# Negated maxima written by ScalarE as four rows of Q, and K's copies queued ahead of the attention output's store on SyncE

## The chip, the cores and the metric

The kernel runs on one core of one Trainium2 chip. The metric is the device time of one execution in microseconds; the number of a kernel is the median over its runs. A profiled execution gives the trace, whose span is shorter than the device time by what lies around it.

## What is computed

A gated cross-attention block followed by a gated mixture of low-rank experts, for 16 batches of 100 tokens (width 256) that attend to 361 context rows each, with 16 heads of 16:

```python
x = x + tanh(g_xattn) * xattn(layernorm(x), ctx, ctx)      # 16 heads of 16
x = x + tanh(g_ffn)   * ffn(layernorm(x))                  # 8 experts, best 2, silu(h1) * h3

def xattn(query, key, value):
    Q, K, V = query @ Wq.T + bq, key @ Wk.T + bk, value @ Wv.T + bv      # then split into heads
    scores = softmax(einsum('bhsd,bhtd->bhst', Q, K) / sqrt(16), axis=-1)
    return (scores @ V) @ Wh.T + bh
```

The change touches the softmax of the attention: its maximum over the 361 context rows, per head and token.

## The kernel before, in words

The order of the work is written out by hand: each engine has its own program, and semaphores join them. The attention is a software pipeline over the batches: `body(i)`, for i from 0 to 14, does several things of several batches, and `last_step(15)` is the last. A step is counted here from the first product with V of one step (`pv_unit`, L1251) to that of the next.

In step i, TensorE makes the scores of batch i+1 (`s_head`, L1221: 16 heads into two banks), of which VectorE takes the negated maximum over the context, one column of `nmax` per head (`head`, L969). It also makes the scores of batch i a second time, transposed (`st_unit`, L1238: 12 units, three of context by four groups q of heads), whose exponential ScalarE takes (`expo`, L529), and K and V of batch i+2 (`k_part` L1191, `v_part` L1203). Then come the 12 products with V. Q and K are held as a high and a low part stacked on 96 partitions (`QS`, `KS`, three buffers each); partition 96 of `KS` is ones and partition 96 of `QS` holds the negated maxima, so the transposed scores come out with the maximum already taken off.

How the maxima get to partition 96: when eight heads are done, TensorE transposes eight columns of `nmax` (`row_turn`, L1226) into a bank, ScalarE copies the 8x100 block to `crow` (`row_copy`, L517), and ScalarE issues a DMA (`row_send`, L521) that lays the eight rows end to end on the one partition. `st_unit` waits for that DMA (semaphores `cr_a`, `cr_b`) before unit 0 and before unit 6. The first half of batch i+1 is copied after `expo(i, 6)` and sent after `expo(i, 9)`; the second half of batch i is copied and sent at the start of step i.

SyncE's queue, in a step: wait for the attention output `on` of batch i-1 (VectorE's `quotient`, L950), store it to `o_dram` (L279: 1,600 pieces of 64 bytes), then eight copies of the high part of K of batch i+2 from `kn` to `KS` (`k_stack`, L244), then wait for the store and load it back as rows (`xr`, L294), which TensorE transposes in the next step (`on_turn`, L1275). GpSimd's queue issues the copies of Q (L333), of the low part of K (L343) and of the context.

After the last products with V, TensorE goes on to the experts. Its first group needs the masked low-rank inputs `uth`, `utl` from VectorE (`first_u`, L889), which in `last_step` stand behind the weights of the two experts (`weights_of_two`, L874).

Of the kernel before, what the change touches and what calls it, by code (L numbers as in the profile page):

```python
# [26 lines left out]
UN = NQ * NT  # L27
VW = DH + 1
# [13 lines left out]
def program(nc, x, ctxT, g_x, g_f, wqT, bq, wkT, bk, wvT, bv, whT, bh,  # L42
            norm_w, w1T, w3T, w2T, agT, b1T, b3T, a2T, b2T, out):
    es = ExitStack()
    with es:
# [64 lines left out]
        KS[1] = sba("KS1", [97, 4, KT, TP], F32R)  # L110
        QS[1] = sba("QS1", [97, 4, 2, KT, S], F32R)
        kn = sba("kn", [128, 2, 2, KT, TP], F32R)
        for n in (2, 0):
            KS[n] = sba(f"KS{n}", [97, 4, KT, TP], F32R)
            QS[n] = sba(f"QS{n}", [97, 4, 2, KT, S], F32R)
# [8 lines left out]
        crow = sba("crow", [H // 2, 2, S], F32R)  # L124
# [59 lines left out]
        names = ("wq_in wk_in wv_in w_in sm_in cr_a cr_b exp_ok xo xi zero craw_ok ident_ok st0 st1 st2 st3 rstd_ok nmr_ok xb_ok xn_ok xn1_ok xnT_t xnT_ok ones va_ok "  # L184
# [41 lines left out]
        def _(sp):  # L226
# [10 lines left out]
            sp.wait_ge(m["ones"], 1)  # L237
            for n in range(1, 3):
                sp.dma_start(KS[n][96:97].rearrange("o g j t -> o (g j t)").bitcast(F32),
                             KS[0][96:97].rearrange("o g j t -> o (g j t)").bitcast(F32)).then_inc(ones_in, 16)  # L240
# [6 lines left out]
            def body(i):  # L247
# [29 lines left out]
                if has_o(i):  # L277
                    wait(sp, "dve_on", i)
                    sp.dma_start(o_dram[i - 1].rearrange("(h s) d -> s h d", h=H), on[:]).then_inc(m["xo"], 16)  # L279
# [5 lines left out]
                if has_k(i) and i >= 0:  # L285
                    for g in range(1, 4):
                        k_stack(i + 2, g)
                if i == 0:
                    sp.wait_ge(m["w_in"], 2 * 16)
                    sp.dma_start(xr[:], v_dram.rearrange("(r c) d -> r (c d)", c=H)).then_inc(m["xi"], 16)  # L290
# [164 lines left out]
        def _(act):  # L455
# [54 lines left out]
            def row_out(b, half):  # L510
                row_copy(b, half)
                row_send(b, half)
# [61 lines left out]
            row_out(0, 0)  # L574
            q_high(2, 1)
# [62 lines left out]
            def body(i):  # L638
# [5 lines left out]
                row_out(i, 1)  # L644
# [18 lines left out]
                row_copy(i + 1, 0)  # L663
                expo(i, 7)
                if has_k(i):
                    v_out(b, 1)
# [4 lines left out]
                row_send(i + 1, 0)  # L671
# [22 lines left out]
            def last_step(i):  # L694
                row_out(i, 1)
# [66 lines left out]
        def _(dve):  # L762
            nc.vector.memset(va[:, :, :, :, DH:VW], 1.0).then_inc(m["va_ok"], 1)
            nc.vector.memset(craw[:, :, :, T:TP], 0.0).then_inc(m["craw_ok"], 1)
            nc.vector.memset(KS[0][96:97].bitcast(F32), 1.0).then_inc(m["ones"], 1)
# [197 lines left out]
            def head(b, h):  # L963
# [4 lines left out]
                pos = h // 4 * 4 + h % 2 * 2 + h % 4 // 2  # L968
# [102 lines left out]
            def last_step(i):  # L1071
# [82 lines left out]
        def _(pe):  # L1154
# [552 lines left out]
```

## Time and profile before

| | us |
|---|---|
| three runs | 513.74, 514.85, 514.95 |
| median | 514.85 |
| the profiled execution | 514.34 |
| its span in the trace | 512.4 |

The profile counts an engine as busy only while an instruction of it runs; PE is TensorE's matmuls, PEld its weight loads (which overlap matmuls), DVE VectorE, ACT ScalarE, POOL GpSimd, SPq and ACTq the queues on which SyncE and ScalarE issue DMAs. An arrow in brackets names what ended an idle stretch, by the semaphores. Numbers such as L1238 are lines of the kernel before.

### The profile page before, as it was taken

Reading aid. Unit: us, or ns where it says so; the run is one execution under the profiler, and the core shown is the slowest. Engines: PE = TensorE matmul, PEld = TensorE weight load, DVE = VectorE, ACT = ScalarE, POOL = GpSimd, SP = SyncE. Lnnn points to the kernel's source line nnn. Section 1 sums busy time; section 2 is a strip of 40 time slices with the busy share of each in tenths; the row PEclk is TensorE's granted clock in tenths of the full one; section 3 lists DMA queues with packets and bytes.
Section 4 is the critical chain, followed back from the end, with each engine's and each line's share of the span. In section 5 each row is a group of like instructions: output and inputs, shape, how many; then the busy total and the mean of one; then the engine's idle time right before and its main releaser. Section 6 shows DMA issues by size and latency. Waiting matters only on the chain.

```text
span 512.4 us, 11752 instructions
## 1 busy us (share of the span) xinstructions
PE 488.6 (95%) x4350; PEld 455.9 (89%) x4350; DVE 358.7 (70%) x767; ACT 267.9 (52%) x584; POOL 283.2 (55%) x339
## 2 busy tenths in 40 slices
PE   7788999999999999999989999999999999999996
PEld 6657998989999998898769999899999999999994
DVE  6866786777787787887667769866486555855444
ACT  4456766666677666667676432444335343243331
POOL 5645565656566666552775446644377344854440
PEclk9989999999999999999999999999999999999999
DMA  6793786688777777554701000010000100001001
GB/s 201 177 285 95 206 219 149 140 176 192 179 171 171 173 164 159 117 121 98 205 17 18 0 1 1 1 32 2 1 0 2 33 1 1 0 2 33 0 1 32
DMA packets 51144, 45.83 MB, mean 89 GB/s; under 512 B 33935, under 2 KB 40115, under 8 KB 51088
## 3 DMA queue, kind: packets, MB, share of 16 engines
q1 hardware_dynamic: 41310, 23.18, 19.6%
q0 software_dynamic: 7504, 18.69, 15.1%
q10 hardware_dynamic: 2274, 3.21, 1.9%
q8 instruction: 35, 0.57, 0.5%
q14 instruction: 21, 0.17, 0.1%
HBM read 20.59 MB, written 6.66 MB: 53 GB/s over the span
## 4 chain that ended last, share of the span: by engine, by line
PE 77%; DMA 8%; DVE 7%; SPq 3%; issue 2%; ACT 2%; POOL 1%; ACTq 0%; DVEq 0%
PE bank L1360 13%; PE bank L1364 7%; PE bank L1221 6%; PE bank L1377 6%; PE bank L1412 6%; PE bank L1238 6%; PE bank L1251 5%; PE bank L1203 5%; DMA QS<-crow 4%; PE bank L1392 4%; PE bank L1191 3%; SPq L244 3%; DMA xr<-o_dram 2%; PE bank L1284 2%; PE bank L1395 2%
## 5 line engine op out<-in xcount | busy, mean ns | idle before, releaser
L969 DVE TENSOR_REDUCE nmax<-bank 100x1 f32<-100x361 f32 x256 | 130.5, 530 | 42.8 <-PE bank L1221 37.0
L419 POOL TENSOR_TENSOR awl<-hb,awh 128x400 fp32r<-128x400 f32 x63 | 70.2, 1115 | 109.1 <-ACT awh L627 109.1
L529 ACT ACTIVATE pt<-bank 120x400 f32<-120x400 f32 (+1 forms) x192 | 90.5, 503 | 28.5 <-PE bank L1238 14.8
L627 ACT ACTIVATE awh<-hb 128x400 fp32r<-128x400 f32 x64 | 34.5, 538 | 119.3 <-DVE hb L905 119.0
L1221 PE MATMUL bank<-KS,QS 96*100 96x362 f32 x256 | 87.2, 359 | 5.2 <-DVE nmax L969 4.6
L898 DVE TENSOR_TENSOR hb<-sil,bank 128x400 f32<-128x400 f32 x64 | 36.5, 570 | 72.3 <-PE bank L1377 38.0
L1238 PE MATMUL bank<-QS,KS 97*120 97x200 f32 (+1 forms) x384 | 67.5, 273 | 3.3 <-DMA QS<-crow 2.3
L328 POOL TENSOR_TENSOR cth<-craw,cth 128x724 fp32r<-128x724 f32 x16 | 27.7, 1730 | 66.5 <-ACT cth L475 58.5
L1238 PEld LDWEIGHTS bank<-QS,KS 97*120 97x120 f32 (+1 forms) x384 | 59.1, 184 | 6.0 <-DMA QS<-crow 3.7
L1221 PEld LDWEIGHTS bank<-KS,QS 96*100 96x100 f32 x256 | 41.6, 167 | 14.3 <-DVE nmax L969 7.4
L333 POOL DMA_DIRECT2D QS<-q_dram x90 | 46.1, 521 | 0.4 <-issue 0.2
L1203 PE MATMUL bank<-wkv,cth 128*120 128x256 f32 (+1 forms) x288 | 45.2, 286 | 0.0
L905 DVE TENSOR_TENSOR hb<-hb,wbT 128x400 f32<-128x400 f32 x64 | 42.9, 670 | 2.1
L1191 PE MATMUL bank<-cth,wkv 128*128 128x362 f32 x192 | 41.9, 330 | 1.0 <-POOL wkv L321 1.0
L343 POOL DMA_DIRECT2D KS<-kn x64 | 32.0, 510 | 19.4 <-DVE kn L812 10.2
L622 ACT ACTIVATE sil<-bank 128x400 f32<-128x400 f32 x64 | 31.6, 494 | 18.1 <-PE bank L1364 12.4
L1203 PEld LDWEIGHTS bank<-wkv,cth 128*120 128x120 f32 (+1 forms) x288 | 39.3, 183 | 0.3 <-issue 0.3
L1251 PE MATMUL bank<-pt,va 120*17 120x100 f32 (+1 forms) x1536 | 36.3, 249 | 0.0
L1251 PEld LDWEIGHTS bank<-pt,va 120*17 120x17 f32 (+1 forms) x1536 | 32.6, 97 | 3.9 <-issue 3.9
L423 POOL TENSOR_TENSOR awsl<-aws,awsh 128x400 fp32r<-128x400 f32 x31 | 35.0, 1129 | 0.0
L1191 PEld LDWEIGHTS bank<-cth,wkv 128*128 128x128 f32 x192 | 32.6, 190 | 1.7 <-POOL wkv L321 1.7
L506 ACT ACTIVATE va<-bank 120x256 f32<-120x256 f32 (+1 forms) x48 | 18.4, 382 | 8.3 <-PE bank L1203 8.2
(220 smaller groups left out, 1114.3 us busy)
## 6 DMA issues: line engine op xcount, KB each, us to landing
KS<-kn SPq DMA_DIRECT2D x128, 90.5 KB, 3.2
KS<-kn POOLq DMA_DIRECT2D x64, 90.5 KB, 3.6
craw<-ctxT POOLq DMA_DIRECT2D x14, 361.0 KB, 5.8
QS<-q_dram POOLq DMA_DIRECT2D x92, 50.0 KB, 4.1
q_dram<-qn ACTq DMA_DIRECT2D x4, 400.0 KB, 3.9
o_dram<-on SPq DMA_DIRECT2D x16, 100.0 KB
xr<-o_dram SPq DMA_DIRECT2D x16, 100.0 KB
y<-xs SPq DMA_DIRECT2D x8, 200.0 KB
```

Source lines behind the costliest of these rows:

```text
L333: pool.dma_start(QS[b % 3][row + DH * odd:row + DH * odd + DH, :, odd, :, :].rearrange("p g j s -> p g (j s)").bitcast(F32), src[odd]).the ...
L419: nc.gpsimd.tensor_tensor(awl[:, g % 2, slot], hb[:, slot], awh[:, g % 2, slot].bitcast(F32), ALU.subtract).then_inc(m["p_awl"], 1)
L529: nc.scalar.activation(pt[0:TW[t], u, :], pT[u % 3][0:TW[t], 0:CS], ACT.Exp, scale=float(DH) ** -0.5).then_inc(m["act_e"], 1)
L898: nc.vector.tensor_tensor(hb[:, slot], sil[:, slot], pU[1][:, 0:CS], ALU.mult).then_inc(m["d_hb"], 1)
L905: nc.vector.tensor_tensor(hb[:, slot], hb[:, slot], wbT[g // FT % 2][:, slot], ALU.mult).then_inc(m["d_aw"], 1)
L969: nc.vector.tensor_reduce(nmax[:, pos:pos + 1], pS[h % 2][0:S, 0:T], AX.X, ALU.max, negate=True).then_inc(m["dve_s"], 1)
L1191: last = mm(pP[(1, 0)[j]][:, 0:TP], wkv[:, 0, hw, k, j * 128:(j + 1) * 128], cth[:, b % 2, hc, k, :], start=p == 0, stop=p == 5)
L1203: last = mm(bank[0:TW[t], 0:D], cth[:, b % 2, hc, k, T0[t]:T0[t] + TW[t]], wkv[:, 1, hw, k, :], start=p == 0, stop=p == 5)
L1221: mm(pS[h % 2][0:S, 0:TP], QS[b % 3][0:96, g, h % 2, j, :], KS[b % 3][0:96, g, j, :], start=True, stop=True).then_inc(m["pe_s"], 1)
L1238: last = mm(pT[u % 3][0:TW[t], j * 2 * S:(j + 1) * 2 * S], KS[b % 3][:, q, j, T0[t]:T0[t] + TW[t]], QS[b % 3][:, q, :, j, :], start=True, ...
L1251: last = mm(pO[32 * g:32 * g + VW, q * S:(q + 1) * S], va[0:TW[t], b % 3, t, 4 * q + g, :], pt[0:TW[t], u, g * S:(g + 1) * S], start=t == ...
L1360: mm(pU[a][:, 0:CS], up_w[a][hw][:, j, fs], tt[hc][c % 2][:, j, :], start=t + j == 0, stop=False)
```

## The change

The negated maxima go to `QS` without a DMA. `KS` and `QS` get 100 partitions in place of 97, and partitions 96 to 99 of `KS` are a 0/1 pattern: partition 96+r is one where r equals twice the parity of the group plus the pair. `QS` holds there, for each group, the four rows of its half, and the 0/1 rows pick the right one. TensorE transposes four columns twice per half (even and odd heads), and ScalarE copies from PSUM straight to the four partitions of `QS`, one copy of 4x400 per group: four per batch in place of two copies of 8x100 and two DMAs. `st_unit` waits for the copy of its own group.

On SyncE the eight copies of K stand ahead of the store of `on`. On TensorE `on_turn` stands after units 9 and 10 in place of before head 11. In VectorE's last step `weights_of_two(0)` stands after `first_sum`. VectorE writes the 0/1 pattern at the start by four copies from the identity, in place of a memset.

```diff
-            nc.vector.memset(KS[0][96:97].bitcast(F32), 1.0).then_inc(m["ones"], 1)
+            dve.wait_ge(m["ident_ok"], 2)
+            for g in range(4):
+                nc.vector.tensor_copy(KS[0][96:96 + MR, g],
+                                      spread(ident[96:96 + MR, 96 + g % 2 * KT:96 + g % 2 * KT + KT].rearrange("p (j o) -> p j o", o=1), 2, TP)).then_inc(m["ones"], 1)
...
-            def row_copy(b, half):
-                act.wait_ge(m["pe_cT"], 2 * b + half + 1)
-                wait(act, ("cr_a", "cr_b")[half], 16 * b)
-                nc.scalar.activation(crow[:, half, :], row_bank(b, half)[0:H // 2, 0:S], ACT.Copy).then_inc(m["act_c"], 1)
-
-            def row_send(b, half):
-                act.wait_ge(m["act_c"], 2 * b + half + 1)
-                act.dma_start(QS[b % 3][96:97, 2 * half:2 * half + 2, :, :, :].rearrange("o a b c d -> o (a b c d)").bitcast(F32),
-                              crow[:, half, :].bitcast(F32)).then_inc(m[("cr_a", "cr_b")[half]], 16)
+            def row_out(b, g):
+                act.wait_ge(m["pe_cT"], 2 * b + g // 2 + 1)
+                if b < 3:
+                    act.wait_ge(m["zero"], b + 1)
+                rows = row_bank(b, g // 2)[0:MR, 0:2 * S].rearrange("p (o h s) -> p o h s", o=2, h=1)
+                nc.scalar.activation(QS[b % 3][96:96 + MR, g], spread(rows, 2, KT), ACT.Copy).then_inc(m["act_c"], 1)
...
-                pos = h // 4 * 4 + h % 2 * 2 + h % 4 // 2
+                pos = h // 8 * 8 + h % 2 * MR + h % 8 // 2
...
-                nc.tensor.transpose(row_bank(b, half)[0:H // 2, 0:S], nmax[:, 8 * half:8 * half + 8],
-                                    ident[0:S, 0:S]).then_inc(m["pe_cT"], 1)
+                for odd in range(2):
+                    at = 8 * half + MR * odd
+                    last = nc.tensor.transpose(row_bank(b, half)[0:MR, odd * S:(odd + 1) * S], nmax[:, at:at + MR], ident[0:S, 0:S])
+                last.then_inc(m["pe_cT"], 1)
...
-                if u == 0:
-                    wait(pe, "cr_a", 16 * (b + 1))
-                if u == UN // 2:
-                    wait(pe, "cr_b", 16 * (b + 1))
+                if t == 0:
+                    pe.wait_ge(m["act_c"], 4 * b + q + 1)
...
                 turned_o(i)
-                weights_of_two(0)
                 first_u(0, 0)
                 first_u(0, 1)
                 first_sum(i)
+                weights_of_two(0)
```

SyncE's queue, the first two steps in which `on` is stored (L279 and, in the change, L287 are the store, L244 the eight copies of K, L294 the load back):

```order
-L279 DMA o_dram<-on 100x16x16
 L244 DMA KS<-kn 32x724 x8
+L287 DMA o_dram<-on 100x16x16
 L294 DMA xr<-o_dram 100x256
-L279 DMA o_dram<-on 100x16x16
 L244 DMA KS<-kn 32x724 x8
+L287 DMA o_dram<-on 100x16x16
 L294 DMA xr<-o_dram 100x256
```

The store moved from ahead of the eight copies to behind them, directly ahead of the load that waits for it.

ScalarE, the middle of a step, before (the exponentials of units 6 to 11, the copy of the maxima, its DMA, and V's evictions):

```order
L529 ACTIVATE pt<-bank 121x400
L517 ACTIVATE crow<-bank 8x100
L529 ACTIVATE pt<-bank 120x400
L506 ACTIVATE va<-bank 120x16x16
L529 ACTIVATE pt<-bank 120x400
L529 ACTIVATE pt<-bank 121x400
L521 DMA QS<-crow 1x8x100
L529 ACTIVATE pt<-bank 120x400 x2
L506 ACTIVATE va<-bank 120x16x16
```

The same in the change:

```order
L522 ACTIVATE pt<-bank 121x400
L522 ACTIVATE pt<-bank 120x400
L515 ACTIVATE QS<-bank 4x400 x2
L506 ACTIVATE va<-bank 120x16x16
L522 ACTIVATE pt<-bank 120x400
L522 ACTIVATE pt<-bank 121x400
L522 ACTIVATE pt<-bank 120x400 x2
L506 ACTIVATE va<-bank 120x16x16
```

The DMA is gone, and two copies of 400 elements per partition stand one exponential later than the one of 100 did, ahead of V's second eviction.

TensorE, the same stretch, before (from the transpose of the maxima to V's last part):

```order
L1226 MATMUL bank<-ident,nmax 8x100
L1203 MATMUL bank<-wkv,cth 120x256 x3
L1221 MATMUL bank<-KS,QS 100x362
L1203 MATMUL bank<-wkv,cth 120x256 x3
L1275 MATMUL bank<-ident,xr 128x100 x2
L1221 MATMUL bank<-KS,QS 100x362
L1238 MATMUL bank<-QS,KS 121x200 x2
L1238 MATMUL bank<-QS,KS 120x200 x2
L1221 MATMUL bank<-KS,QS 100x362
L1203 MATMUL bank<-wkv,cth 120x256 x6
```

The same in the change:

```order
L1227 MATMUL bank<-ident,nmax 4x100 x2
L1202 MATMUL bank<-wkv,cth 120x256 x3
L1220 MATMUL bank<-KS,QS 100x362
L1202 MATMUL bank<-wkv,cth 120x256 x3
L1220 MATMUL bank<-KS,QS 100x362
L1237 MATMUL bank<-QS,KS 121x200 x2
L1237 MATMUL bank<-QS,KS 120x200 x2
L1274 MATMUL bank<-ident,xr 128x100 x2
L1220 MATMUL bank<-KS,QS 100x362
L1202 MATMUL bank<-wkv,cth 120x256 x6
```

One transpose more stands at the top, and the two transposes of `xr` stand three rows later.

## Rows read from the trace of the kernel before

**Rows 1.** Page, part 1: TensorE's busy us, share of the span, instructions.

```profile
PE 488.6 (95%) x4350; PEld 455.9 (89%) x4350; DVE 358.7 (70%) x767; ACT 267.9 (52%) x584; POOL 283.2 (55%) x339
```

**Rows 2.** Step: length, busy PE, PEld, DVE, ACT, POOL (count), clock, DMA share, GB/s.

```profile
96.31:110.85 14.54, 13.77 (x179) 12.70 (x178) 10.69 (x25) 9.24 (x22) 8.94 (x14) 1.00 0.81 173
152.27:165.61 13.34, 13.34 (x179) 12.66 (x178) 10.69 (x25) 9.04 (x22) 8.78 (x14) 1.00 0.79 172
193.28:207.33 14.05, 13.53 (x179) 12.66 (x178) 10.70 (x25) 9.15 (x22) 8.78 (x14) 1.00 0.79 160
```

**Rows 3.** Waits of TensorE's weight loads, whole span: us, times, longest.

```profile
PEld bank L1238 <- DMA QS<-crow: 3.7, 6, 0.8
PEld bank L1275 <- issue: 1.4, 2, 0.7
```

**Rows 4.** Timeline, step from 68.70 us: ScalarE's issue; a weight load (start us, us; idle before).

```profile
71.71 0.63 ACTq L521 DMA_DIRECT2D QS<-crow  x1
77.49 0.29 PEld L1238 LDWEIGHTS bank<-QS,KS 97*121 97x121 f32 x2 [0.72 <-DMA QS<-crow]
```

**Rows 5.** Chain that ended last, in order of time: start us, us, what.

```profile
71.71 5.74 DMA QS<-crow
101.05 6.37 DMA xr<-o_dram
```

**Rows 6.** Timeline of SyncE's queue: merged issues, and one of them alone.

```profile
49.27 5.82 SPq L244 DMA_DIRECT2D KS<-kn  x8
91.78 9.17 SPq L244 DMA_DIRECT2D KS<-kn  x8
161.22 7.98 SPq L244 DMA_DIRECT2D KS<-kn  x8
169.30 0.47 SPq L294 DMA_DIRECT2D xr<-o_dram  x1
91.78 2.75 SPq L244 DMA_DIRECT2D KS<-kn  x1
```

**Rows 7.** Timeline of ScalarE, step from 152.27 us.

```profile
155.00 0.24 ACT L517 ACTIVATE crow<-bank 8x100 fp32r<-8x100 f32 x1
158.11 0.56 ACT L500 ACTIVATE kn<-bank,bks 128x362 fp32r<-128x362 f32 x1
158.57 1.84 ACT L529 ACTIVATE pt<-bank 120x400 f32<-120x400 f32 x4
162.52 0.39 ACT L506 ACTIVATE va<-bank 120x256 f32<-120x256 f32 x1 [0.27 <-PE bank L1203]
```

**Rows 8.** Waits of SyncE's queue, whole span: us, times, longest.

```profile
SPq L294 <- DMA o_dram<-on: 4.8, 2, 2.7
```

**Rows 9.** Timeline of TensorE, step from 152.27 us (transposes, V projection).

```profile
161.34 0.25 PE L1226 MATMUL bank<-ident,nmax 100*8 100x100 f32 x1
161.37 0.59 PE L1203 MATMUL bank<-wkv,cth 128*120 128x256 f32 x3
162.32 0.34 PE L1275 MATMUL bank<-ident,xr 100*128 100x100 f32 x2
163.24 0.88 PE L1203 MATMUL bank<-wkv,cth 128*120 128x256 f32 x6
```

**Rows 10.** Timeline of TensorE, step from 234.98 us and the step after.

```profile
244.50 0.51 PE L1302 MATMUL bank<-ident,tx 100*128 100x100 f32 x4
266.34 0.45 PE L1364 MATMUL bank<-uth,b1sh 128*128 128x400 f32 x1 [1.12 <-DVE utl L889]
```

**Rows 11.** Timeline of VectorE: the start, and the last two steps.

```profile
10.14 0.54 DVE L773 CAST cth<-craw 128x724 fp32r<-128x724 f32 x1 [2.01 <-DMA craw<-ctxT]
246.63 0.63 DVE L846 SCALAR_TENSOR_TENSOR ttl<-bank,nw,tth 128x400 fp32r<-128x400 f32 x1 [0.45 <-ACT tth L607]
260.92 1.06 DVE L874 TENSOR_SCALAR wbT<-bank 128x400 f32<-128x400 f32 x2 [0.91 <-PE bank L1343]
261.90 1.78 DVE L889 TENSOR_TENSOR uth<-uTh,mk 128x800 fp32r<-128x800 f32 x1
```

More of the change, by code:

```diff
@@ L27 @@
 UN = NQ * NT
+MR = 2 * KT
 VW = DH + 1
@@ L109, in program @@
         KS, QS = [None] * 3, [None] * 3
-        KS[1] = sba("KS1", [97, 4, KT, TP], F32R)
-        QS[1] = sba("QS1", [97, 4, 2, KT, S], F32R)
+        KS[1] = sba("KS1", [96 + MR, 4, KT, TP], F32R)
+        QS[1] = sba("QS1", [96 + MR, 4, 2, KT, S], F32R)
         kn = sba("kn", [128, 2, 2, KT, TP], F32R)
         for n in (2, 0):
-            KS[n] = sba(f"KS{n}", [97, 4, KT, TP], F32R)
-            QS[n] = sba(f"QS{n}", [97, 4, 2, KT, S], F32R)
+            KS[n] = sba(f"KS{n}", [96 + MR, 4, KT, TP], F32R)
+            QS[n] = sba(f"QS{n}", [96 + MR, 4, 2, KT, S], F32R)
         va = sba("va", [121, 3, NT, H, VW])
@@ L182, in program @@
                        (a2[:, fs], a2h[:, fs], a2l[:, fs]), (w2[:, fs], w2h[:, fs], w2l[:, fs])]
[L184 removed]
+        names = ("wq_in wk_in wv_in w_in sm_in exp_ok xo xi zero craw_ok ident_ok st0 st1 st2 st3 rstd_ok nmr_ok xb_ok xn_ok xn1_ok xnT_t xnT_ok ones va_ok "
                  "q_mm q_h q_l tg_ok bh_ok tbh_ok wkv_h wkv_l ctx_ha ctx_h ctx_l pe_k act_kh dve_kl pe_v act_v "
@@ L236, in _ @@
             x_load(3)
-            sp.wait_ge(m["ones"], 1)
+            sp.wait_ge(m["ones"], 4)
             for n in range(1, 3):
-                sp.dma_start(KS[n][96:97].rearrange("o g j t -> o (g j t)").bitcast(F32),
-                             KS[0][96:97].rearrange("o g j t -> o (g j t)").bitcast(F32)).then_inc(ones_in, 16)
+                sp.dma_start(KS[n][96:96 + MR].rearrange("o g j t -> o (g j t)").bitcast(F32),
+                             KS[0][96:96 + MR].rearrange("o g j t -> o (g j t)").bitcast(F32)).then_inc(ones_in, 16)
             def k_stack(b, g):
@@ L276, in body @@
                     sp.dma_start(wh[:], whT).then_inc(m["w_in"], 16)
-                if has_o(i):
-                    wait(sp, "dve_on", i)
-                    sp.dma_start(o_dram[i - 1].rearrange("(h s) d -> s h d", h=H), on[:]).then_inc(m["xo"], 16)
                 if has_k(i) and i >= 0:
@@ L287, in body @@
                         k_stack(i + 2, g)
+                if has_o(i):
+                    wait(sp, "dve_on", i)
+                    sp.dma_start(o_dram[i - 1].rearrange("(h s) d -> s h d", h=H), on[:]).then_inc(m["xo"], 16)
                 if i == 0:
@@ L574, in _ @@
             row_out(0, 0)
+            row_out(0, 1)
             q_high(2, 1)
@@ L643, in body @@
                     nc.scalar.activation(osb[:].rearrange("p q s -> p (q s)"), pO[:, 0:CS], ACT.Copy).then_inc(m["act_o"], 1)
-                row_out(i, 1)
+                row_out(i, 2)
+                row_out(i, 3)
                 expo(i, 0)
@@ L662, in body @@
                 expo(i, 6)
-                row_copy(i + 1, 0)
                 expo(i, 7)
+                row_out(i + 1, 0)
+                row_out(i + 1, 1)
                 if has_k(i):
@@ L694, in last_step @@
             def last_step(i):
-                row_out(i, 1)
+                row_out(i, 2)
+                row_out(i, 3)
                 expo(i, 0)
@@ L1258, in o_turn @@
                 else:
-                    wait(pe, "act_c", min(2 * i + 1, 2 * B))
+                    wait(pe, "act_c", min(4 * i + 2, 4 * B))
                     wait(pe, "dve_x1", i - 2)
@@ L1267, in on_turn @@
                 if has_s(i):
-                    wait(pe, "act_c", 2 * i + 3)
+                    pe.wait_ge(m["act_c"], 4 * i + 6)
                 elif has_o(i):
@@ L1292, in token_turn @@
                     if j == 0:
-                        pe.wait_ge(m["act_c"], 2 * (B - 1))
+                        pe.wait_ge(m["act_c"], 4 * (B - 1))
                     else:
@@ L1323, in u_proj @@
                     elif a:
-                        pe.wait_ge(m["act_c"], 2 * B)
+                        pe.wait_ge(m["act_c"], 4 * B)
                     for t, (hw, hc) in enumerate(TERMS):
@@ L1500, in _ @@
             s_head(0, 11)
-            pe.wait_ge(m["act_c"], 1)
+            pe.wait_ge(m["act_c"], 2)
             v_proj(1, 1)
@@ L1520, in body @@
                 wait(pe, "act_v", min(NT * (i + 2), NT * B))
-                wait(pe, "act_c", 2 * i)
+                wait(pe, "act_c", 4 * i)
                 row_turn(i, 1)
@@ L1527, in body @@
                         pe.wait_ge(m["tbh_ok"], 1)
-                    pe.wait_ge(m["act_c"], 2 * i + 1)
+                    pe.wait_ge(m["act_c"], 4 * i + 2)
                     wait(pe, "dve_x1", i - 2)
@@ L1537, in body @@
                 if has_k(i):
-                    pe.wait_ge(m["act_c"], 2 * i + 2)
+                    pe.wait_ge(m["act_c"], 4 * i + 4)
                     k_part(b, 1, 0, 3)
@@ L1574, in body @@
                     v_part(b, 1, 3, 6)
-                if has_y(i):
-                    on_turn(i)
                 s_head(i + 1, 11)
@@ L1581, in body @@
                 st_unit(i, 10)
+                if has_y(i):
+                    on_turn(i)
                 s_head(i + 1, 12)
@@ L1597, in last_step @@
                 pe.wait_ge(m["act_v"], NT * B)
-                pe.wait_ge(m["act_c"], 2 * i)
+                pe.wait_ge(m["act_c"], 4 * i)
                 row_turn(i, 1)
```

5 lines of the change are left out of this document (removed).

## The prediction

> **What bounds the kernel now.** I began with the page's busy times: TensorE's matmuls cover 95% of the span [rows 1], so only its own work or its idle time can be won. Next I cut the attention into its 14 steps and asked for busy time by step [rows 2]. The granted clock is 1.00, the upper of the two levels, in all three rows shown. The reader is to see that a step is not a constant: one without any stall takes 13.34 us, with TensorE busy for all of it, while others take 14.05 and 14.54. VectorE is busy for 10.7 us of a step, ScalarE for 9.0 to 9.2 and GpSimd for 8.8 to 8.9, so all three have slack. The excess over 13.34 is therefore waiting, and the table of waits says for what: the weight loads of the transposed scores (L1238) waited six times, 3.7 us together, for the DMA of the maxima, and those of `xr` (L1275) twice, 1.4 us [rows 3]. The sizes agree with the steps: the step at 193.28 us is 0.71 longer than the clean one and holds one wait for `xr` of 0.7.
>
> Why the DMA is late: in the step from 68.70 us ScalarE issues it at 71.71, and the weight load goes at 77.49 after 0.72 us of idle [rows 4]. The chain shows 5.74 us from issue to landing [rows 5], for 3.1 KB. The `xr` stall has another story: on the chain its load takes 6.37 us [rows 5], and it was issued only after the eight copies of K, which in that step took 9.17 us of SyncE's queue [rows 6]. Of these the first alone took 2.75 us [rows 6], standing directly behind the store with its 1,600 small pieces; in the first step, where no store stands ahead, all eight took 5.82 [rows 6].
>
> **The change, part by part.** The sum is made against the profiled execution, 514.34 us, which is 0.5 below the median of 514.85.
>
> *The DMA of the maxima goes.* The unit that waited now needs only ScalarE's copy, made at the start of the step, some 5 us before unit 6. Six waits: **-3.7 us**. What is late next at that place? In the step from 152.27 us the same order ran without a wait, in 13.34 us [rows 2], so nothing else binds there within the 0.7 to be won.
>
> *K ahead of the store.* ScalarE finishes the high part of K at 158.11+0.56 = 158.67 [rows 7]; the eight copies, with no store ahead, end 5.82 later [rows 6], at 164.5. The store goes then. Its landing was waited for twice, at most 2.7 us [rows 8], in the late steps where no copies of K run; that gives 167.3. The load is issued in 0.47 [rows 6] and lands, if it takes as long as the slowest one, 6.37 later [rows 5], at 174.1. The transposes of `xr` stood at 162.32 [rows 9], so they are due at 162.32+13.34 = 175.7 in the next step, and a little later in the new order. The load is in time by 1.6 us or more, so both waits go: **-1.4 us**. The move of `on_turn` itself adds no work. K lands earlier than before, and nothing waited for it.
>
> *Transposes.* 32 more on TensorE, which is full. Bounds: the matmul behind the present one starts 0.03 us after it (161.34 to 161.37) [rows 9]; four transposes with 128 stationary columns take 0.51 where one takes 0.25, so (0.51-0.25)/3 = 0.09 each [rows 9, 10]. These have four columns, between the two; I take 0.06. 32 x 0.06 = **+1.9 us** (1.0 to 2.9).
>
> *ScalarE's copies.* Four exponentials of 400 elements take 1.84 us, 0.46 each [rows 7]; so four copies are 1.84 a batch, where two copies of 0.24 [rows 7] and two issues of 0.63 [rows 4] were 1.74. At the start of a step the first exponential is as late as before. In the middle, two copies follow the transposes (161.34+0.06+0.25 = 161.65) and end at 162.57; V's eviction of 0.39 [rows 7] then ends at 162.96, and the V part that needs the bank starts at 163.24 [rows 9], 163.30 with the transpose added. So it is hidden, with 0.3 us to spare. One place is not: in the step from 234.98 us VectorE stood 0.45 us for ScalarE's eviction of the tokens at 246.63 [rows 11], and the last scores of that step wait for VectorE. Two copies of 0.46 replace one of 0.24 and an issue of 0.63 that may have run beside an exponential: between 0.05 and 0.68 later; **+0.4 us**.
>
> The row of ScalarE, 0.46 us for 400 elements, differs from a rule. The Trainium skill (ScalarE: Activation LUTs, Rules for kernel authors) budgets about 0.3 us per instruction and 0.83 ns per element, an estimate of 0.63 us for such a copy. By it the four copies would be 2.5 us a batch, the token term +0.7, and the sum 0.3 us less of a gain.
>
> *VectorE in the last step.* The weights of the experts (1.06 us, after 0.91 of waiting) go behind `uth`, `utl` [rows 11]. TensorE stood 1.12 us for `utl` [rows 10]; the two products can start at least 1.06 us and up to 1.97 earlier than 261.90 [rows 11]. Part could be lost to GpSimd's products running at the same time, so between 0 and -1.4; I take **-1.1 us**. The weights now come after the first sum, some 5 us before their first use.
>
> *The 0/1 pattern.* Four copies of 724 elements on VectorE; one cast of that size took 0.54 us, and stood 2.01 us waiting for the context [rows 11]. Even all of 4 x 0.54 = 2.2 us, without the memset that it replaces, is almost covered by that wait. Its cover is the context's load. **0**.
>
> Sum: -3.7 - 1.4 + 1.9 + 0.4 - 1.1 = -3.9 us, so 510.4 for an execution such as the profiled one, and with the 0.5 to the median **510.9 us**.
>
> **The rivals.** *R1: ScalarE takes the DMA's place.* The margin of 0.34 us in the middle of the step is used up if a copy to four partitions takes 0.63 in place of 0.46; each 0.1 beyond costs two copies x 13 steps = 2.6 us. At 0.75 each, 3.1 us of the gain are gone: 514.0. For it: a copy to partitions 96 to 99 is nowhere in the trace, and the eviction already stands behind the transposes. Against: exponentials of the same length, also out of PSUM, take 0.46. The Trainium skill's budget of 0.63 (same section) is just the point where R1 begins; the trace speaks against it so far.
>
> *R2: the store becomes SyncE's bound, and it is slower.* Before, eight copies of K lay between the store and the wait for it; now SyncE stands still until it has landed, behind eight copies that are still on their way. A step of SyncE is copies + landing + 0.47 of load issue. If the copies stay at the 7.98 us of the clean step [rows 6], because the 16 DMA engines are 79% busy [rows 2] and not because of the store, then a landing of more than 5.0 us makes SyncE's step longer than 13.4, `xr` comes late, and TensorE stops at `on_turn` in every step. At 5.74, the longest landing of a small transfer in the rows [rows 5], that is 14.2 us, 0.75 too long, x 12 steps = +9.0; the 1.4 of `xr` isn't won: 510.9+1.4+9.0 = 521. With copies at 5.82 it would need a landing of over 7.1. Against it: 5.82 where no store stands ahead, and the 2.75 of the first copy behind a store. The Trainium skill (DMA: Bandwidth & Descriptors, Rules for kernel authors) says to issue a DMA early, compute, and wait for its semaphore late; this change does the reverse with the store. By that rule R2 is the case to fear; no row here shows a store behind copies.
>
> *R3: the waits only change places.* TensorE arrives 0.7 us earlier at heads whose maxima VectorE hasn't taken, or the second transposes cost 0.09 and the tail gives nothing: 514.85 - 3.7 - 1.4 + 2.9 + 0.7 + some 0.7 of new waits = 514.0, no change. Against it: VectorE has 2.6 us of slack in a step [rows 2].
>
> **How the numbers follow.** About 0.3%, 1.5 us, is what a measurement of this kernel can tell from no change. The forecast has 0.70, all of it faster than 513.3; its own range is 508.8 (transposes at 0.03, tail at -1.4, tokens at 0.05, and an execution as fast as the lowest of the three runs) to 513. R1 and R3 have 0.09 each, both within 0.3%; R2 has 0.12, slower. The range leaves out R2 and a little of the forecast's lower end: 508.6 to 514.4.
>
> **What would show it.** Right: no wait of L1237 (the transposed scores' new line) for a DMA; the clean steps all between 13.3 and 13.6 us; the eight copies near 5.8 us; the load of `xr` landing well ahead of `on_turn`; the experts' first group without a wait for `utl`. Wrong: copies to `QS` above 0.6 us with V's last part waiting for ScalarE (R1); SyncE's queue waiting for the store over 5 us, with TensorE idle before `on_turn` (R2); waits of the scores for VectorE's maxima that grow by several us (R3).

## The result and the profile after

| | before | after |
|---|---|---|
| median of 40 runs each, us | 513.09 | 515.65 |
| lowest to highest, us | 508.99 to 515.57 | 514.40 to 517.10 |
| profiled execution, us | 514.34 | 515.01 |
| its span, us | 512.4 | 513.2 |

The changed kernel is slower: ratio 1.0046 [1.0035, 1.0057], 2.6 us by the medians. The forecast of 510.9 is missed on the other side of no change, and 515.65 lies 1.25 above the top of the range. Two things in the table matter for the reading. Before's runs spread over 6.6 us and after's over 2.7. And the execution of before that was profiled was 1.25 us above its median, so the waits read from it may have been larger than usual; its trace is the only one of that kernel.

The line of the products with V divides an execution into a start, the 15 steps, and the rest. This is that line of the changed kernel, then that of before (count, ns min/median/max, start of the first and of the last, shapes):

```profile
L1250 PE MATMUL bank<-pt,va x1536: 247/248/262, 59.7 to 265.6; 120*17 120x100 f32 x128, 121*17 121x100 f32 x64
```

```profile
L1251 PE MATMUL bank<-pt,va x1536: 247/248/262, 55.4 to 263.7; 120*17 120x100 f32 x128, 121*17 121x100 f32 x64
```

The start grew by 4.3 us; the stretch of the steps went from 208.3 to 205.9, **-2.4**; the rest from 512.4-263.7 = 248.7 to 513.2-265.6 = 247.6, **-1.1**. So the steps and the experts gained 3.5, close to what the sum said, and the start took more than all of it.

The start, in the changed kernel's timeline of VectorE and GpSimd (start us, us; a single copy of the pattern, the group of four, the memsets of `QS`, the first and second of which took 1.43):

```profile
1.50 5.83 DVE L763 CAST KS<-ident 4x724 fp32r<-4x724 f32 x4 [0.38 <-POOL ident L312]
...
1.50 3.18 DVE L763 CAST KS<-ident 4x724 fp32r<-4x724 f32 x1 [0.38 <-POOL ident L312]
...
4.60 1.84 DVE L763 CAST KS<-ident 4x724 fp32r<-4x724 f32 x1
...
6.37 0.52 DVE L763 CAST KS<-ident 4x724 fp32r<-4x724 f32 x1
...
1.49 1.43 POOL L317 MEMSET QS<- 100x1600 f32 x1
...
4.24 1.82 POOL L317 MEMSET QS<- 100x1600 f32 x1
...
7.74 1.40 DVE L779 BATCH_NORM_STATS2 stats<-xs 100x6 f32<-100x256 f32 x4
```

The same place before (GpSimd's three memsets as one group, VectorE's memset of the ones, the first statistics):

```profile
1.50 4.17 POOL L317 MEMSET QS<- 97x1600 f32 x3
...
1.80 2.47 DVE L765 MEMSET KS<- 1x2896 f32 x1 [0.68 <-issue]
...
4.68 1.41 DVE L780 BATCH_NORM_STATS2 stats<-xs 100x6 f32<-100x256 f32 x4
```

A copy of 724 elements takes 0.52 us once GpSimd is done, at 6.06. The first one started with GpSimd's first memset and ended only behind the second, at 4.68; the third memset, caught by it, took 1.82 in place of 1.43; the second copy then stood until the third memset was over. The first statistics of the layer norm started at 7.74, where before's started at 4.68. Before's own memset on VectorE, 2.47 us long, ran beside GpSimd's without delaying them (1.43 each).

The Trainium skill (SBUF — State Buffer, Who interferes with whom) says that a copy on VectorE in a two-port mode and a GpSimd instruction exclude each other for a whole instruction, whichever started first going on, while a VectorE instruction outside these modes with at most one SBUF input runs beside GpSimd. The traces agree on both points: 3.18 us for the copy that started last, and in the trace of before a memset of VectorE that began at 1.80, within GpSimd's first, and ended at 4.27, within its last. No view names the mode in which an instruction ran; that the copies ran in a two-port mode is inferred from how they waited.

TensorE behind it, in the changed kernel and then before:

```profile
11.24 1.60 PE L1166 MATMUL bank<-ident,xn 100*128 100x100 f32 x8 [3.33 <-DVE xn L797]
13.52 4.56 PE L1177 MATMUL bank<-xnT,wq 128*128 128x400 f32 x8 [0.69 <-ACT xnT L479]
```

```profile
8.18 0.92 PE L1167 MATMUL bank<-ident,xn 100*128 100x100 f32 x8 [0.49 <-DVE xn L798]
9.82 2.92 PE L1178 MATMUL bank<-xnT,wq 128*128 128x400 f32 x8 [0.72 <-ACT xnT L479]
```

And its clock, two stretches of the changed kernel and the second of them before (length, busy PE, PEld, DVE, ACT, POOL with counts, granted clock, DMA share, GB/s):

```profile
8.00:12.00 4.00, 0.76 (x5) 0.76 (x6) 3.22 (x14) 1.30 (x3) 0.28 (x1) 0.75 0.75 217
12.00:18.00 6.00, 5.31 (x15) 3.01 (x14) 2.04 (x10) 2.63 (x5) 3.93 (x3) 0.60 0.42 125
```

```profile
12.00:18.00 6.00, 4.98 (x33) 4.29 (x31) 5.38 (x17) 2.87 (x7) 2.96 (x3) 1.00 0.54 172
```

TensorE stood 3.33 us for the first normalised tokens, its clock was at the lower level (1.2 GHz) from about 10 to 17 us, the transposes of the tokens took 1.60 us and the eight products of the first Q 4.56; in before's trace the clock was 1.00 from 8 to 18 us, the wait 0.49, and the two took 0.92 and 2.92. So to the delay of 3.06 (7.74-4.68) the slower clock added 0.7 and 1.6; a wait of 1.02 for the weights of K and V, which before had next, was covered by that, and 4.3 was left. Both traces have one more stretch at the lower level in the start (30.0 to 33.5 before, 33.5 to 37.5 after), which takes no part in the difference.

The steps. First the step that answers to the clean one of [rows 2], then the two transposes [rows 9], the copies of ScalarE by shape (busy us, mean ns), and SyncE's queue in that step [rows 6]:

```profile
154.23:167.73 13.50, 13.50 (x181) 12.82 (x180) 10.84 (x25) 10.29 (x24) 8.77 (x14) 1.00 0.74 171
```

```profile
163.38 0.33 PE L1227 MATMUL bank<-ident,nmax 100*4 100x100 f32 x2
163.50 0.59 PE L1202 MATMUL bank<-wkv,cth 128*120 128x256 f32 x3
```

```profile
L515 ACT ACTIVATE QS<-bank 4x400 fp32r<-4x400 f32 x64 | 28.0, 483 | 3.9 <-PE bank L1227 3.2
```

```profile
160.81 5.48 SPq L244 DMA_DIRECT2D KS<-kn  x8
166.33 0.52 SPq L287 DMA_DIRECT2D o_dram<-on  x1
170.24 0.29 SPq L294 DMA_DIRECT2D xr<-o_dram  x1
```

A clean step is 13.50 against 13.34, so two transposes more cost 0.16, 0.08 each. ScalarE's copies take 0.48. The eight copies of K take 5.5 in place of 8, and the load of `xr` follows the store at 3.9 us. In TensorE's waits there is none for a DMA of the maxima and none for `xr`. What is new there:

```profile
PEld bank L1166 <- DVE xn L797: 4.3, 2, 3.6
PEld bank L1237 <- ACT pt L522: 1.6, 2, 0.9
```

The second was one wait of 0.92 before; the new one, 0.68 at 247.68, is in the step of `body(14)`, the last before `last_step`, where ScalarE's copies now stand ahead of an exponential. That step took 13.73 in place of 13.12.

### The profile page after: what moved, and what is told of

Same layout as the page of the kernel before. It is cut to its first block, busy times and chain, and to the rows that moved or that the text cites. A ratio compares the mean times of both kernels' runs of the same rounds, so it can differ in the third digit from the quotient of the medians.

```text
span 513.2 us, 11833 instructions
## 1 busy us (share of the span) xinstructions
PE 491.9 (96%) x4382; PEld 459.9 (90%) x4382; DVE 363.0 (71%) x770; ACT 287.3 (56%) x616; POOL 282.8 (55%) x339
## 4 chain that ended last, share of the span: by engine, by line
PE 87%; DVE 7%; ACT 2%; issue 2%; DVEq 0%; POOL 0%; ACTq 0%; POOLq 0%
PE bank L1359 13%; PE bank L1220 8%; PE bank L1237 7%; PE bank L1202 7%; PE bank L1363 7%; PE bank L1376 6%; PE bank L1411 6%; PE bank L1250 6%; PE bank L1190 6%; PE bank L1391 4%; PE bank L1177 3%; PE bank L1283 3%; PE bank L1394 2%; PE bank L1326 2%; DVE nmax L968 1%
## 5 line engine op out<-in xcount | busy, mean ns | idle before, releaser
L968 DVE TENSOR_REDUCE nmax<-bank 100x1 f32<-100x361 f32 x256 | 131.1, 529 | 37.5 <-PE bank L1220 31.5
L522 ACT ACTIVATE pt<-bank 120x400 f32<-120x400 f32 (+1 forms) x192 | 87.6, 507 | 12.7 <-PE bank L1237 11.6
L1237 PE MATMUL bank<-QS,KS 100*120 100x200 f32 (+1 forms) x384 | 66.9, 272 | 1.4 <-ACT pt L522 1.4
L1237 PEld LDWEIGHTS bank<-QS,KS 100*120 100x120 f32 (+1 forms) x384 | 59.1, 184 | 2.3 <-ACT pt L522 1.6
L515 ACT ACTIVATE QS<-bank 4x400 fp32r<-4x400 f32 x64 | 28.0, 483 | 3.9 <-PE bank L1227 3.2
## 6 DMA issues: line engine op xcount, KB each, us to landing
KS<-kn SPq DMA_DIRECT2D x128, 90.5 KB, 3.2
KS<-kn POOLq DMA_DIRECT2D x64, 90.5 KB, 3.4
```

Source lines behind the costliest of these rows:

```text
L522: nc.scalar.activation(pt[0:TW[t], u, :], pT[u % 3][0:TW[t], 0:CS], ACT.Exp, scale=float(DH) ** -0.5).then_inc(m["act_e"], 1)
L968: nc.vector.tensor_reduce(nmax[:, pos:pos + 1], pS[h % 2][0:S, 0:T], AX.X, ALU.max, negate=True).then_inc(m["dve_s"], 1)
L1237: last = mm(pT[u % 3][0:TW[t], j * 2 * S:(j + 1) * 2 * S], KS[b % 3][:, q, j, T0[t]:T0[t] + TW[t]], QS[b % 3][:, q, :, j, :], start=True, ...
```

## The experiments

The theory from the traces: VectorE's copies of the pattern, held by GpSimd's memsets, and the clock that fell behind them cost all that was lost, and the steps are as forecast. Rivals: the copies are slow by themselves, or the start is late for another reason. The first three runs test that; the later ones take the steps apart. All comparisons are with before's runs on the same chip. "First V", "steps" and "rest" below are from the line of the products with V of each trace, as above.

| run | median, us | ratio to before | first V | steps | rest |
|---|---|---|---|---|---|
| e1_pattern_late | 513.06 | 1.0017 [0.9990, 1.0043] | 57.2 | 205.8 | 247.6 |
| e2_pool_waits | 513.74 | 1.0014 [0.9982, 1.0046] | 58.5 | 205.8 | 247.7 |
| e3_warm | 514.58 | 1.0032 [1.0002, 1.0061] | 60.8 | 205.8 | 247.7 |
| e4_rows_alone | 519.91 | 1.0145 [1.0101, 1.0190] | 57.1 | 212.2 | 248.5 |
| e5_sync_alone | 509.78 | 0.9941 [0.9913, 0.9968] | 54.4 | 204.0 | 248.6 |
| e6_weights_back | 512.27 | 0.9981 [0.9958, 1.0004] | 55.7 | 205.8 | 248.5 |
| e7_transposes_twice | 516.82 | 1.0072 [1.0042, 1.0102] | 56.1 | 211.8 | 247.1 |
| e9_rows_of_k_later | 512.04 | 0.9985 [0.9957, 1.0013] | 55.6 | 205.8 | 247.7 |
| e10_sync_and_weights | 508.36 | 0.9898 [0.9857, 0.9939] | 54.4 | 204.3 | 247.6 |
| e11_store_later_only | 508.58 | 0.9902 [0.9866, 0.9938] | 52.8 | 205.2 | 248.6 |
| e12_turn_later_only | 512.21 | 0.9961 [0.9931, 0.9991] | 55.9 | 207.7 | 248.5 |
| e13_after_rows_of_k_later | 515.40 | 1.0039 [1.0012, 1.0065] | 60.5 | 205.8 | 247.7 |

Before and e5, e10, e11 and e12 have the same start in the program; their first V lies between 52.8 and 55.9, so single starts differ by up to 3 us. Part of that is the clock: every trace but e11's has a stretch at the lower level between 25 and 40 us, and four products with Wq at 29.4 us took 1.58 in e11 and 2.60 in e5. The rest repeats to some tenths, and so do the steps of the kernels with the four rows; with the DMA of the maxima and the new order on SyncE they lie between 204.0 and 205.2. The steps of e4 and e7 each hold a stretch at the lower clock that the others don't have (249.5 to 253.5 and 263.0 to 266.5).

### The start

**e1: the copies behind the second batch's normalisation.**

```diff
-            dve.wait_ge(m["ident_ok"], 2)
-            for g in range(4):
-                nc.vector.tensor_copy(KS[0][96:96 + MR, g], ...)
...
             normed(0, 2)
+            dve.wait_ge(m["ident_ok"], 2)
+            for g in range(4):
+                nc.vector.tensor_copy(KS[0][96:96 + MR, g], ...)
             ctx_high(0)
```

> The change with VectorE's four copies of the 0/1 pattern placed later: behind the first two normalized batches, ahead of the cast of the context, where VectorE stood idle for 2 us in the kernel before. Theory T: the change lost 4.3 us before the first product with V (59.72 us against 55.38), because the copies ran beside GpSimd's clearing of QS and held up VectorE's first statistics by 3.1 us, and because TensorE's clock then fell; the rest of the change gained some 3.5 us. T expects copies of about 0.5 us each, the first product with V at 55 to 56 us and 515.65 - 4.3 = 511.3 us, some 1.8 below the 513.09 of the kernel before. Rival U: a copy whose source repeats one element is slow wherever it stands (1.5 us each): then 5.8 us stand where 2 are hidden, the first product comes at about 59 us, and the time is 515.

The four copies, with GpSimd's memsets over, and the first statistics:

```profile
4.91 1.41 DVE L775 BATCH_NORM_STATS2 stats<-xs 100x6 f32<-100x256 f32 x4 [2.98 <-DMA xs<-x]
...
8.39 1.88 DVE L977 CAST KS<-ident 4x724 fp32r<-4x724 f32 x4
```

The clock of the same trace:

```profile
12.00:18.00 6.00, 5.05 (x32) 4.26 (x32) 5.51 (x19) 2.88 (x7) 3.12 (x3) 1.00 0.56 153
```

Together 1.88 us where they took 5.83. The clock is 1.00 again and Q's first products take 2.92. First V came at 57.2, 2.5 earlier than in the changed kernel, and the median fell from 515.65 to 513.06 (the ratio to before from 1.0046 to 1.0017). That is not all that T asked for, 55 to 56 and 511.3; e9 looks at what was left. Also seen: without the copies VectorE waits 2.98 us for `x` at the start. There was a cover at their old place, enough for four copies of 0.5 us.

**e2: the copies stay, GpSimd's memsets wait for them** (`pool.wait_ge(m["ones"], 4)` ahead of the memsets).

> The change as it is, but GpSimd clears QS only when VectorE's four copies are done. T: the copies take 0.52 us each, as the last of them did in the changed kernel when GpSimd was through, end at 3.6 us in place of 7.3, and the start is as in the kernel before: 511.3 us. U: the copies still take 5.8 us together, and the time stays at 515 to 516.

```profile
1.51 1.88 DVE L764 CAST KS<-ident 4x724 fp32r<-4x724 f32 x4 [0.38 <-POOL ident L312]
```

At the same place and with the same operands the four now take 1.88, so the 3.18 and 1.84 came from the overlap with GpSimd. The 511.3 was missed all the same (513.74), and first V came at 58.5. GpSimd's memsets, now 2 us later, held another instruction of VectorE, which took 0.17 before:

```profile
6.14 1.50 DVE L787 TENSOR_SCALAR rv<-mv 100x4 f32<-100x4 f32 x1
```

It ended at 7.64, as the last memset did (7.63). The load of Q was late as well, 5.46 us behind its store in place of 4.57, and this trace has two stretches at the lower clock between 25 and 37 us in place of one.

**e3: 54 warm-up transposes on TensorE in place of 34**, to keep the clock up until the late tokens.

> The change as it is, with 54 in place of 34 transposes of the identity on TensorE at the start, so that TensorE has work until the first normalized batch comes. T says that 3.1 of the 4.3 us are VectorE's delay and that the first products with Wq (4.56 us in place of 2.92) took 1.6 more because the granted clock fell to its lower level after TensorE's idle time. T expects a clock of 1.00 from 12 to 18 us, products with Wq in 2.9 us, the first product with V at about 58.1 us and 514.0 us. If the clock falls for another reason, the time stays at 515.65.

```profile
12.00:18.00 6.00, 5.32 (x12) 2.73 (x10) 1.99 (x11) 2.54 (x5) 3.98 (x3) 0.50 0.40 120
```

Missed: the transposes were over at 9.35, the tokens' transposes followed at 11.30, and from 12 to 18 us the clock was at the lower level. Nothing was won at the start. So in the traces the share of the clock in the 4.3 us could not be taken away by itself; it is read from durations (1.60 against 0.92 and 4.56 against 2.92, 2.3 us, of which 1.0 met a wait that before had anyway).

The times say more. For every execution the granted clock, averaged over its span, is on record. Of e3's twelve, one had 0.999 and took 511.40 us; seven had 0.992 or 0.993 and took 514.23 to 514.80; four had 0.989 or 0.990 and took 515.78 to 516.15. Of e2's, two had 0.999 and took 511.08 and 511.47, and eight had 0.992 and took 512.38 to 514.63. The changed kernel never had more than 0.992 in its 40; those at 0.992 took 514.40 to 514.58, all the others 515.01 or more, while before's executions lie at 0.996 in the middle and reach 1.0. In e3 the copies are at their slow place, and still the one execution whose clock stayed up was 2.8 us faster than the next. That makes the clock's share about as large as the whole loss of 2.6 against before. It is not shown by a trace, since none of that execution is kept.

**e9: e1, and the two copies of the pattern to the other K buffers issued later.** In e1 TensorE waited 1.93 us for Q's load at the first scores. Ahead of the first store of Q on SyncE stood the transfers `KS<-KS`, now 45.2 KB each in place of 11.3. e9 issues them after the load of `wh`.

```diff
-            sp.wait_ge(m["ones"], 4)
-            for n in range(1, 3):
-                sp.dma_start(KS[n][96:96 + MR]..., KS[0][96:96 + MR]...).then_inc(ones_in, 16)
...
                     sp.dma_start(wh[:], whT).then_inc(m["w_in"], 16)
+                    sp.wait_ge(m["ones"], 4)
+                    for n in range(1, 3):
+                        sp.dma_start(KS[n][96:96 + MR]..., KS[0][96:96 + MR]...).then_inc(ones_in, 16)
```

> The changed kernel with the four pattern copies behind the second batch's normalisation (as in e1_pattern_late) and with the two copies of the pattern into the other K buffers issued on SyncE only after the load of wh, so that they no longer stand ahead of the first store of Q. Theory W (these two transfers, four pieces of 11.6 KB each, slow the first store of Q behind them): from the store's issue to the issue of the Q loads about 4.6 us, as before, in place of e1's 6.25; no wait of 1.9 us at the first scores; first product with V at 55.4 to 56.0 in place of 57.19; time about 511.3, faster than the kernel before by 1.0 to 2.5. Rival (the start scatters from one execution to the next, whatever stands ahead of the store): first product with V still near 57 and time about 513, the same as before.

SyncE's queue in e1, and in e9:

```profile
13.64 2.30 SPq L251 DMA_DIRECT2D q_dram<-qn  x2
...
19.89 2.84 SPq L259 DMA_DIRECT2D QS<-q_dram  x4
```

```profile
13.13 2.21 SPq L247 DMA_DIRECT2D q_dram<-qn  x2
...
17.61 2.02 SPq L255 DMA_DIRECT2D QS<-q_dram  x4
```

From the store to the load 4.48 us, as before the change (17.97-13.40 = 4.57), in place of 6.25; first V at 55.6, and 55.7 and 56.1 in the two other kernels with this edit. The expected time of 511.3 was not quite reached, and the ratio's interval holds 1. The edit also has a price: the moved transfers come late for their first use, and a weight load of the scores waits 1.08 us for them at 44.73 (e6: 1.24, e13: 1.09). **e13** makes the same edit in the changed kernel itself, where the store comes long after those transfers:

> The changed kernel, pattern copies at their place at the start, with only the two copies into the other K buffers issued after the load of wh. Theory W (these two transfers matter only where the first store of Q comes right behind them; here it comes 8.8 us later): the time stays at the changed kernel's 515.6, first product with V near 59.7. Rival (they cost by something else, such as SyncE's queue time): about 1 us less, 514.6, as from e1_pattern_late to e9_rows_of_k_later.

515.40: nothing, as the theory has it. The size of the effect is within the scatter of single starts, so it is supported, not shown; whether it is the size of the transfers or their place ahead of the store was not tried.

### The steps

**e7: e9 with each half's transposes done twice** (`for odd in (0, 1, 0, 1)`).

> e9_rows_of_k_later with each half's two transposes of the maxima done twice, 64 more in all. Theory (a step is TensorE's own time, and a transpose costs what the change's steps rose by, 0.08 us): clean steps 13.82 in place of 13.50, and the time 64 x 0.08 = 5.1 us above e9_rows_of_k_later. Rival (a transpose costs 0.03 to 0.06 and the rest of the 0.16 per step comes from elsewhere, such as another order at the banks): 2 to 4 us above, steps 13.62 to 13.75.

A clean step of e7 and one of e9:

```profile
155.47:169.32 13.85, 13.85 (x185) 13.17 (x184) 10.84 (x24) 10.30 (x24) 8.77 (x15) 1.00 0.67 164
```

```profile
152.50:166.00 13.50, 13.50 (x182) 12.81 (x180) 10.83 (x24) 10.29 (x24) 8.78 (x15) 1.00 0.71 168
```

Four transposes more cost 0.35, **0.09 each**, and 64 of them 4.78 us by the medians, 0.075 each. The theory holds: the 0.16 us that a step grew is the two transposes.

**e4: the maxima by ScalarE alone**, with SyncE's order, `on_turn` and the weights as before (the pattern late, as in e1).

```diff
                 if has_k(i):
                     v_part(b, 1, 3, 6)
+                if has_y(i):
+                    on_turn(i)
                 s_head(i + 1, 11)
...
                 st_unit(i, 10)
-                if has_y(i):
-                    on_turn(i)
```

> The maxima as four rows alone, with the pattern written late; SyncE's order, the place of on_turn and the experts' weights are as in the kernel before. By the terms of the trace: no wait for the DMA of the maxima (-3.7 us in the profiled execution), 32 transposes at 0.08 (+2.6), the tokens (+0.4): -0.7 against the kernel before, not to be told from no change; the two waits for xr and the wait for utl of 1.1 us stay. A rival in which the DMA of the maxima also slowed the other transfers expects 2 us or more below the kernel before.

```profile
PEld bank L1274 <- ACT QS L515: 7.2, 14, 1.4
```

Far off: at its old place `on_turn` waits in every step for ScalarE's two row copies (`pe.wait_ge(m["act_c"], 4 * i + 6)`), which end later than the one short copy did. So the move of `on_turn` adds no work, but the rows cannot do without it: these waits are 7.2 us in all. (By the medians e4 is 6.9 above e1, 519.91 against 513.06, but e1 also has SyncE's order and the weights.) What the rows do with `on_turn` moved and SyncE's order as before was not run.

**e5: SyncE's order and `on_turn`'s place alone**, on the kernel before; then each of the two by itself, **e11** the order, **e12** the place. The diff is that of the order; `on_turn` moves the other way than in e4's diff.

```diff
-                if has_o(i):
-                    wait(sp, "dve_on", i)
-                    sp.dma_start(o_dram[i - 1]..., on[:]).then_inc(m["xo"], 16)
                 if has_k(i) and i >= 0:
...
+                if has_o(i):
+                    wait(sp, "dve_on", i)
+                    sp.dma_start(o_dram[i - 1]..., on[:]).then_inc(m["xo"], 16)
                 if i == 0:
```

> The kernel before (maxima by DMA, row of ones) with only SyncE's K copies ahead of the store of the attention output, and on_turn at the change's place. Theory (the two parts are nearly independent, this one worth the two waits for xr, 1.4 us): the eight copies of K take 5.4 to 6.0, no wait for xr, the waits for the DMA of the maxima stay at about six, time about 1.0 to 1.5 below the kernel before. Rival (the DMA of the maxima lands later with the K copies earlier in the same queue hardware, or on_turn's new place costs): waits for the maxima grow, and the time is the same or above.

> The kernel before with only SyncE's copies of K ahead of the store; on_turn at its old place. Theory (the gain of e5_sync_alone is SyncE's: K copies behind no store land early, and the DMAs of the maxima behind them are late less often): waits for the DMA of the maxima three or fewer, eight copies of K in 5.0 to 6.0, time 509.5 to 510.8. Rival (the place of on_turn makes the gain, because xr is now late at the old place): waits for xr of 0.5 us or more in most steps, time 513 or above.

> The kernel before with only on_turn at the change's place, behind units 9 and 10. Theory (on_turn's place is worth at most the two waits for xr and half of an on_turn that waits for ScalarE): time 0 to 1.4 below the kernel before, the eight copies of K still 8 to 9 us, five or six waits for the DMA of the maxima. Rival (on_turn's place makes the gain of e5_sync_alone): about 510.

TensorE's waits for the DMA of the maxima in the three, e5, e11 and e12:

```profile
PEld bank L1238 <- DMA QS<-crow: 1.7, 3, 1.0
```

```profile
PEld bank L1238 <- DMA QS<-crow: 2.9, 4, 1.1
```

```profile
PEld bank L1238 <- DMA QS<-crow: 5.2, 6, 1.6
```

SyncE's copies of K in a middle step of e11, and of e12:

```profile
154.19 5.60 SPq L244 DMA_DIRECT2D KS<-kn  x8
```

```profile
148.60 8.12 SPq L244 DMA_DIRECT2D KS<-kn  x8
```

e5 gained more than the 1.0 to 1.5 us expected, 3.4 by the medians, with three waits in place of about six. The order alone makes the kernel faster by 3.2 to 6.9 us (the ratio's interval), and with the old place of `on_turn` nothing waits for `xr`. The size is flattered by the clock, the gain is not made by it: at a granted clock of 0.999 or 1.0 e11's three executions took 507.98 to 509.00 and before's five on that chip 511.03 to 512.24. The place alone gives at most 3.5 us and leaves both the slow copies of K and the six waits. With the order the waits for the maxima are fewer and shorter in sum, 1.7 to 2.9 us where they are 3.7 and 5.2 with the store ahead of the copies of K. Why the DMA's landing depends on that was not followed further.

**e6: e9 with the weights of the experts back**, and **e10: e5 with the weights moved.** The diff is e10's; e6's is its reverse.

```diff
                 turned_o(i)
-                weights_of_two(0)
                 first_u(0, 0)
                 first_u(0, 1)
                 first_sum(i)
+                weights_of_two(0)
```

> e9_rows_of_k_later with the weights of the experts back in their old place, ahead of the two halves of u. Theory: the wait for utl of about 1.1 us comes back and the time is 1.1 above e9_rows_of_k_later (about 512.4). Rival (the products of the experts are bound by something else a little later): the wait comes back, but the time moves by less than 0.4.

> e5_sync_alone with the weights of the experts behind the first sum, as in the change; the maxima stay a row brought by DMA. Theory (what is good in the change is SyncE's order and the weights; the rows of ScalarE and the pattern cost): the wait for utl goes, time 0.3 to 1.1 below e5_sync_alone, about 509.1, and faster than both kernels of the case. Rival (the wait for utl only moves on): the same as e5_sync_alone, 509.8.

The wait that the move takes away, in e6:

```profile
PEld bank L1363 <- DVE utl L884: 1.5, 1, 1.5
```

In every trace the rest is 248.5 to 248.7 with the weights in the old place and 247.1 to 247.7 in the new one, so by the traces the move is worth some 1.0 us. By the times it isn't shown: the medians of e6 and e9 are 0.2 apart, as the rival had it, with intervals that overlap. e10 has the lowest median of the study, 508.36, ahead of both kernels of the case; e11 and it can't be told apart by their times. e9 has all that e10 has and the four rows with their pattern besides: 0.9985 [0.9957, 1.0013] of before against 0.9898 [0.9857, 0.9939]. So beside the new order the rows cost time.

## Why the prediction was wrong

**The step that failed is "The 0/1 pattern ... 0".** It priced a copy at 0.54 us by a cast that ran while GpSimd stood idle (before, from 5.67 to 10.76 us) [rows 11], and named the wait for the context as cover. The copies do not stand there but at the very start, beside GpSimd's memsets, where the four took 5.83 us. The cover at that place was the landing of `x`, at 4.3 to 4.9 us in e2 and e1, and it would have hidden copies of 0.5. Priced at what it did in this trace the term is +4.3: 3.06 of late statistics, and 1.3 that TensorE's clock, for which the sum had no term, added behind them (by e3's one execution at 0.999 the clock's share is larger; the split stays open). Moving the copies gave 2.6 back by the medians (e1), and 1.0 more came with e9, from another comparison.

**The rest of the sum held against the profiled execution.** Steps and last step -2.4 against -3.7-1.4+1.9+0.4 = -2.8; the weights -1.1 against -1.1. In detail:

- *Transposes*: 0.08 to 0.09 each, not 0.06, so 2.6 to 2.9 in place of 1.9. That is the upper bound of the prediction, the row of the 128-column transposes [rows 10]: with four stationary columns a transpose cost about what it cost there with 128. The term was 0.7 to 1.0 too small, and that the steps came out near the sum all the same is partly luck.
- *ScalarE's copies*: 0.48, near 0.46; R1 did not come. The Trainium skill's budget (ScalarE: Activation LUTs, Rules for kernel authors), an estimate of 0.63 for 400 elements, is given there for an instruction whose bias is a pointer operand. These copies name no bias, so it was no estimate for them. The +0.4 taken for one late place came out as a wait of 0.7 more for an exponential (1.6 against 0.9), at another place than the tokens named.
- *K ahead of the store*: copies 5.5 against 5.82, the store's landing 3.9 us where the prediction took 2.7 from a place without copies, still in time: no wait for `xr`. R2 needed copies that stay at 8 us; they didn't.
- *The DMA's waits, -3.7, were not the rows' alone to win.* With SyncE's order they are 1.7 to 2.9 anyway (e5, e10, e11), while the rows cost 2.6 to 2.9 in transposes and 0.7 in the wait for an exponential. So the steps are 204.0 to 205.2 long without the rows and 205.8 with them. The sum gave the rows 0.8 to 2.0 us that the order wins by itself, and a profile of the change can't show it: only the parts alone do.

**The miss in numbers.** From the profiled execution the sum led to 514.34-3.9 = 510.4; the profiled execution of the changed kernel took 515.01, 4.6 more: 4.3 of the start and 0.3 of the rest (-3.5 instead of -3.9). The two profiled executions differ by 0.7 us and the medians by 2.6: before's lay 1.25 above its median, after's 0.64 below. So the typical execution of before had less to win than the rows showed. Longer waits would explain it, as its granted clock, 0.996, was the usual one, but with one trace that is argued, not shown. The prediction's base was off by more, 514.85 from three runs against 513.09 from 40.

The start is therefore not all of the miss. With the start mostly repaired, in e9, the change stands at 0.9985 [0.9957, 1.0013] of before, and the forecast was 0.992 (510.9/514.85). What is left lies in that base and in a start that is still not quite before's; how it divides stays open.

**The rivals.** The sign was that of R2, the mechanism that of none. R3's waits for VectorE's maxima did not grow: 7.4 us before, 6.6 after. No rival looked at the start, which no term but one touched.

## What to carry to other kernels

A row's duration holds for the company it was measured in: before pricing an added instruction, look at what the other engines run at the place where it will stand, and above all a VectorE copy beside GpSimd. A change of several parts is best summed with each part alone and with all but that part, since two parts that remove the same waits can't both be paid for them; here the move of one store was the gain, and the part that the change was named for cost, beside that move, more than it brought. And where executions of one kernel differ by 1%, waits read from one trace are a sample.

## What was not expected of the hardware

- Four VectorE copies of 4x724 took 5.83 us beside three GpSimd memsets and 1.88 without them; the held copy in turn lengthened a memset from 1.43 to 1.82. In e3 the first copy was held by all three memsets and took 4.55. A TENSOR_SCALAR of 100x4 that takes 0.17 alone took 1.50 in e2 beside such a memset. A VectorE memset of 1x2896 beside GpSimd's took 2.47 and held none of them up (1.43 each).
- Behind a store of 1,600 pieces of 64 bytes, eight transfers of 90.5 KB took 7.3 to 9.2 us to issue on the same queue (before and e12); ahead of it 5.0 to 6.4 (after, e5, e10, e11).
- TensorE's clock was at the lower level from about 10 to 17 us in the changed kernel, where TensorE had stood 3.33 us, and from about 12 to 18.6 in e3, where it had stood 1.95 behind a longer run of transposes; where it had stood 0.49 (before), 1.59 (e1) and 1.75 us (e2) it stayed at the upper one up to 18 us. The same program can go either way: one of e3's twelve executions had a granted clock of 0.999, the others 0.989 to 0.993.
